# Score banks, product banks and the copy of the values in a two-layer attention kernel

## The diff under test

In full iterations the scores use a ring of three banks: the two score banks and the bank that held the weighed context. The scores of a pair then wait for one head of the pair before, not two. The weighed context uses the second bank of the turned probabilities, and the second half of a turn waits until that context is emptied. The three product banks become one ring for the products of both engines. The copy of the first layer's values from PSUM moves from VectorE to ScalarE. Many jobs change their place in the schedule of the filling and full iterations; the draining schedule stays. `score_bank`, `weigh_bank` and `bank_of` are the functions that give the banks.

```diff
--- before.py
+++ after.py
@@ -35,9 +35,9 @@
 BLOCKED = {(s, q) for s in "ABC" for q in range(QUADS)}
 
 
-DVE_JOBS = {"xT": 1, "cT": 1, "q": 4, "v": 4, "kc": 1, "wo": 1,
+DVE_JOBS = {"xT": 1, "cT": 1, "q": 4, "kc": 1, "wo": 1,
             "qs": 1, "ks": 1, "vs": 1, "os": 1, "qc": 1, "oc": 1, "hd": 1, "y": 1}
-ACT_JOBS = {"k": 4, "vc": 1, "x1T": 1, "x2T": 1, "x3T": 1, "h": 3}
+ACT_JOBS = {"k": 4, "v": 4, "vc": 1, "x1T": 1, "x2T": 1, "x3T": 1, "h": 3}
 
 
 
@@ -129,32 +129,39 @@
     late = [job("os", 0, "c")] * bool(carried)
     head = [dma("k", "C"), job("x1T"), job("mask")]
     after = {
-        ("A", 0): late + [job("ks"), dma("save k", "B"), ln("ln1")],
-        ("A", 1): [dma("k", "B"), job("qs"), dma("save q", "B")],
-        ("A", 2): [dma("q", "B"), job("x2T"), job("v", 0)],
-        ("A", 3): [job("qc"), dma("save q", "C"), job("k", 2), job("q", 2)],
+        ("A", 0): late + [dma("save k", "B"), job("ks"), dma("save q", "B")],
+        ("A", 1): [dma("k", "B"), job("qs"), ln("ln1"), job("v", 0)],
+        ("A", 2): [job("x2T"), dma("q", "B"), job("q", 2), job("qc"), io("value_c")],
+        ("A", 3): [job("k", 2), dma("save q", "C"), job("v", 1)],
         ("A", 4): [dma("q", "C"), job("oc"), job("vs")],
-        ("A", 5): [io("value_c"), ln("ln2"), job("v", 1)],
+        ("A", 5): [ln("ln2")],
         ("B", 0): [job("x3T"), job("v", 2)],
-        ("B", 1): [job("hd"), job("h", 0), res("res3", 0)],
-        ("C", 0): [job("h", 1), res("res3", 1)],
-        ("C", 1): [job("q", 3), res("res2", 0)],
-        ("B", 2): [job("h", 2), res("res2", 1)],
-        ("B", 3): [job("k", 3), res("res1", 0)],
-        ("A", 6): [half("y"), res("res1", 1)],
-        ("A", 7): [job("y"), res("res0", 0)],
-        ("C", 2): [io("load"), job("v", 3), ln("ln3")],
-        ("C", 3): [io("store"), job("kc")],
-        ("B", 4): [job("vc")],
-        ("B", 5): [io("save_c"), job("xT")],
-        ("B", 6): [job("cT")] + [half("wo")] * closed,
+        ("B", 1): [res("res3", 0), res("res3", 1), job("h", 0)],
+        ("C", 0): [job("hd")],
+        ("C", 1): [job("h", 1), job("q", 3), res("res2", 0), res("res2", 1)],
+        ("B", 2): [],
+        ("B", 3): [res("res1", 0), job("k", 3), job("h", 2)],
+        ("A", 6): [half("y"), res("res1", 1), res("res0", 0)],
+        ("A", 7): [],
+        ("C", 2): [job("y")],
+        ("C", 3): [io("load"), job("kc")],
+        ("B", 4): [job("v", 3), io("save_c"), io("store"), job("vc")],
+        ("B", 5): [job("xT"), job("cT"), ln("ln3")],
+        ("B", 6): [half("wo")] * closed,
         ("B", 7): [job("wo")] * closed,
-        ("C", 4): [ln("ln0"), job("q", 0, "x")] * closed,
-        ("C", 5): [job("k", 0, "x")] * closed,
-        ("C", 6): [job("q", 1, "x")] * closed,
+        ("C", 4): [job("k", 0, "x")] * closed,
+        ("C", 5): [job("q", 0, "x")] * closed,
+        ("C", 6): [job("q", 1, "x"), ln("ln0")] * closed,
         ("C", 7): [job("k", 1, "x")] * closed,
     }
 
+    if present == {"x", "a"}:
+
+        after = {place: [x for x in jobs if x[1:3] not in (("res0", 0), ("load", 0))] for place, jobs in after.items()}
+        after["A", 0] = [job("k", 1)] + after["A", 0]
+        head += [res("res0", 0), io("load")]
+    if present == {"x"}:
+        first = first[:3]
     steps += here(head)
     line = Line(steps, carried, blocked)
     for o in order:
...
@@ -272,7 +280,7 @@
         make = last_schedule if "m4" in self.present else schedule
         self.steps = make(*(() if make is last_schedule else (self.present,)), carried, self.blocked)
         self.pairs = [s for s in self.steps if s[0] == "S"]
-        self.banks = [s for s in self.steps if s[0] == "J" and s[1] in DVE_JOBS]
+        self.banks = [s for s in self.steps if s[0] == "J" and s[1] != "mask"]
 
         self.by_blocks = (before.by_blocks if before else []) + [
             (name, p // 2) in self.blocked for _, name, p, _ in self.pairs if p % 2 == 0]
...
@@ -389,8 +397,7 @@
         ps_s = [bank("ps_s0"), bank("ps_s1")]
         ps_t = [bank("ps_t0"), bank("ps_t1")]
         ps_av = bank("ps_av")
-        ps_gd = [bank("ps_gd0"), bank("ps_gd1")]
-        ps_ga = bank("ps_ga")
+        ps_g = [bank("ps_g0"), bank("ps_g1"), bank("ps_g2")]
         two = lambda t: t[:, :].rearrange("p (a n) -> p a n", a=2)
 
         w_in = {n: sem("w_in_" + n) for n in ("bias0", "bias_v", "bo0", "out0", "attn1", "mlp", "small", "mask")}
@@ -456,13 +463,9 @@
         def jobs_of(name):
             return DVE_JOBS.get(name) or ACT_JOBS[name]
 
-        ring = {**{n: (lambda s: s[0] == "J" and s[1] in DVE_JOBS) for n in DVE_JOBS},
-                **{n: (lambda s: s[0] == "J" and s[1] in ACT_JOBS) for n in ACT_JOBS}}
-
         def bank_of(body, step):
-            if step[1] in ACT_JOBS:
-                return ps_ga
-            return ps_gd[(body.base[1] + body.banks.index(("J",) + step[1:])) % 2]
+
+            return ps_g[(body.base[1] + body.banks.index(("J",) + step[1:])) % 3]
 
         LN_AFTER = {"wo": "ln0", "os": "ln1", "oc": "ln2", "y": "ln3"}
         LN_ROWS = {"ln0": ("g0", "b0"), "ln1": ("g1", "b1"), "ln2": ("g2", "b2"), "ln3": ("g3", "b3")}
@@ -472,6 +475,16 @@
 
         def place(p):
             return 4 * (p // 4) + 2 * (p % 2) + (p // 2) % 2
+
+        def score_bank(body, step, e):
+
+            if body.full:
+                return (ps_s + [ps_av])[(2 * body.place(step) + e) % 3]
+            return ps_s[e]
+
+        def weigh_bank(body):
+
+            return ps_t[1] if body.full else ps_av
 
         def bodies():
             body = None
...
@@ -646,7 +660,7 @@
         @block.tensor
         def _(pe):
             def wait_bank_free(body, step):
-                past = body.earlier(step, 2 if step[1] in DVE_JOBS else 1, ring[step[1]])
+                past = body.earlier(step, 3, lambda s: s[0] == "J" and s[1] != "mask")
                 if past:
                     (_, name, i, _), b = past
                     pe.wait_ge(taken[name], count(b, jobs_of(name), i + 1))
@@ -770,11 +784,16 @@
                 past = body.earlier(step, 1, lambda x: x[0] == "S")
                 if past:
                     (_, s0, p0, _), b0 = past
-                    pe.wait_ge(masked[s0], count(b0, HEADS, 2 * p0 + 2))
+
+                    same = body.full and (body.pairs.index(step) or body.before.full)
+                    pe.wait_ge(masked[s0], count(b0, HEADS, 2 * p0 + (1 if same else 2)))
+                if body.full and not body.before.full and step == body.pairs[0]:
+                    _, s0, quad0, _ = weighing = [x for x in body.before.steps if x[0] == "W"][-1]
+                    pe.wait_ge(ctx_out[s0], count(body.before.batch(weighing), QUADS, quad0 + 1))
                 for t in range(TT):
                     for e in range(2):
                         r = slice(HALF * e, HALF * (e + 1))
-                        last = nc.tensor.matmul(two(ps_s[e])[:, t, :], q[r, t * P:(t + 1) * P], k[r],
+                        last = nc.tensor.matmul(two(score_bank(body, step, e))[:, t, :], q[r, t * P:(t + 1) * P], k[r],
                                                 start=True, stop=True)
                         if t == TT - 1:
                             last.then_inc(scored[s], 1)
@@ -789,6 +808,13 @@
                     pe.wait_ge(copied_first, 2 * body.turned_so(quad, False) + e + 1)
                 elif quad:
                     pe.wait_ge(copied_second, 2 * (quad - 1) + e + 1)
+                if e == 1:
+                    last = [x for x in body.steps[:body.steps.index(step)] if x[0] == "W"]
+                    if last and body.full:
+                        pe.wait_ge(ctx_out[last[-1][1]], count(body.batch(last[-1]), QUADS, last[-1][2] + 1))
+                    elif not last and body.before and body.before.full:
+                        last = [x for x in body.before.steps if x[0] == "W"]
+                        pe.wait_ge(ctx_out[last[-1][1]], count(body.before.batch(last[-1]), QUADS, last[-1][2] + 1))
                 for kt in range(TT):
                     for qt in range(TT):
                         last = nc.tensor.transpose(two(ps_t[e])[:, kt, qt * P:(qt + 1) * P],
@@ -822,6 +848,7 @@
                     pe.wait_ge(taken["vs"], count(b, 1, 1))
                 else:
                     pe.wait_ge(v_loaded, count(b, 16, 16))
+                ps = weigh_bank(body)
                 past = body.earlier(step, 1, lambda x: x[0] == "W")
                 if past:
                     (_, s0, quad0, _), b0 = past
@@ -831,14 +858,14 @@
                         for kt in range(TT):
                             for e in range(2):
                                 h = 4 * (quad % 2) + 2 * j + e
-                                last = weighted(two(ps_av)[e * DH0:(e + 1) * DH0, j, :],
+                                last = weighted(two(ps)[e * DH0:(e + 1) * DH0, j, :],
                                                 v0[:, kt, h * DH0:(h + 1) * DH0], j, e, kt)
                 else:
```

(23 more changed lines are left out.)

## What the kernel has to compute

```python
q, k, v = x @ Wq + bq, ctx @ Wk + bk, ctx @ Wv + bv            # 256 -> 16 heads x 64
x = layernorm(attention(q, k, v, mask_bf0) @ Wo + bo + x)
x = layernorm(x + attention(x, x, x, mask_ik1) @ o_w + o_b)    # 16 heads x 16
x = layernorm(x + attention(x, ctx, ctx) @ co_w + co_b)        # 16 heads x 16
x = layernorm(x + relu(x @ lin1_w + lin1_b) @ lin2_w + lin2_b)
```

## The kernel as it stood

| | before |
|---|---|
| time, median of 3 | 1893.57 us (1890.61 to 1894.02) |
| profiled execution | 1884.11 us, span 1882.4 us |
| TensorE busy | 1739.3 us, 92% |
| VectorE busy | 1304.5 us, 69% |
| ScalarE busy | 1197.7 us, 64% |
| GpSimd busy | 986.1 us, 52% |
| granted TensorE clock, mean | 0.987 |

### Its profile

How to read it: one execution, slowest core, us unless ns; L and a number is a source line. 1 busy time by engine, 2 the same in 40 slices (tenths; PEclk the granted TensorE clock), 3 DMA queues, 4 the chain that set the end, 5 groups by cost and what they waited for, 6 DMA issues and landing times.

```text
span 1882.4 us, 37642 instructions
## 1 busy us (share of the span) xinstructions
PE 1739.3 (92%) x11456; PEld 1298.9 (69%) x11456; DVE 1304.5 (69%) x5194; ACT 1197.7 (64%) x3985; POOL 986.1 (52%) x1030
## 2 busy tenths in 40 slices
PE   7799999999999999999999999999999999998887
PEld 5666677676766767677676776767677676776565
DVE  4365777686867768676777768778676877757863
ACT  3264676666666676766666676666766666666752
POOL 3143555646555464655546464555646555454842
PEclk9999999999999999999999999999999999999989
DMA  7421416575665857566575756757576675703110
GB/s 156 116 91 64 141 64 218 159 248 167 207 214 165 264 168 237 168 201 227 164 259 162 222 174 197 243 161 260 147 229 196 189 244 164 225 29 124 68 57 12
DMA packets 223174, 319.97 MB, mean 170 GB/s; under 512 B 31488, under 2 KB 192000, under 8 KB 214784
## 3 DMA queue, kind: packets, MB, share of 16 engines
q1 hardware_dynamic: 219856, 317.55, 54.1%
q10 hardware_dynamic: 3120, 0.01, 0.1%
HBM read 166.49 MB, written 151.00 MB: 169 GB/s over the span
## 4 chain that ended last, share of the span: by engine, by line
PE 53%; DVE 17%; DMA 13%; SPq 6%; ACT 5%; issue 5%; POOL 0%; DVEq 0%; POOLq 0%; ACTq 0%
PE ps_gd L657 22%; PE ps_ga L657 9%; PE ps_s L777 7%; PE ps_t L794 7%; PE ps_av L817 7%; DMA p_kept<-blocks 6%; DVE prob L1076 5%; DMA prob_b<-p_kept 4%; ACT prob L899 3%; SPq L570 3%; SPq L553 3%; DVE blocks L1099 2%; DMA k_parts_B<-k_hl 2%; DVE res_ln L1052 2%; DVE stats_ln L1037 2%
## 5 line engine op out<-in xcount | busy, mean ns | idle before, releaser
L1201 POOL TENSOR_TENSOR prob<-prob,recip 128x512 f32<-128x512 f32 x768 | 786.3, 1045 | 729.4 <-DVE recip L1087 725.0
L899 ACT ACTIVATE prob<-prob,ext 128x256 f32<-128x256 f32 x1536 | 757.7, 499 | 45.0 <-DVE ext L1076 42.8
L909 ACT ACTIVATE prob_t<-ps_t 128x512 f32<-128x512 f32 x384 | 227.0, 595 | 388.4 <-PE ps_t L794 387.2
L794 PE MATMUL ps_t<-ident,prob 128*128 128x128 f32 x1920 | 305.7, 284 | 5.3 <-DVE prob_b L1108 5.1
L899 ACT ACTIVATION_READ_ACCUMULATOR prob<-prob,ext 128x1 f32 x1536 | 295.0, 192 | 0.0
L794 PEld LDWEIGHTS ps_t<-ident,prob 128*128 128x128 f32 x1920 | 219.4, 142 | 89.7 <-issue 44.0
L1076 DVE CUSTOM_DVE_ANT_0 prob<-ps_s,mask_a 128x256 f32<-128x256 f32 x512 | 186.7, 421 | 117.0 <-PE ps_s L777 113.3
L1076 DVE CUSTOM_DVE_ANT_0 prob<-ps_s,mask_b 128x256 f32<-128x256 f32 x512 | 186.7, 420 | 85.3 <-PE ps_s L777 84.4
L1076 DVE CUSTOM_DVE_ANT_0 prob<-ps_s,zero 128x256 f32<-128x256 f32 x512 | 185.9, 419 | 69.7 <-PE ps_s L777 69.7
L1099 DVE STREAM_TRANSPOSE blocks<-prob 128x512 f32<-128x512 f32 x288 | 185.3, 681 | 7.7 <-DMA p_kept<-blocks 7.3
L777 PE MATMUL ps_s<-k_ctx,q 64*128 64x256 f32 x1024 | 145.5, 402 | 12.2 <-DVE ext L1076 7.6
(11 more groups left out here) (98 smaller groups left out, 2779.4 us busy)
## 6 DMA issues: line engine op xcount, KB each, us to landing
p_kept<-blocks SPq DMA_DIRECT2D x576, 128.0 KB, 2.4
prob_b<-p_kept SPq DMA_DIRECT2D x144, 512.0 KB, 3.4
k_parts_C<-k_hl SPq DMA_DIRECT2D x64, 256.0 KB, 4.5
k_parts_B<-k_hl SPq DMA_DIRECT2D x64, 256.0 KB, 2.8
k_B<-k_parts_B SPq DMA_DIRECT2D x16, 1024.0 KB, 6.3
q_parts_B<-q_hl SPq DMA_DIRECT2D x64, 256.0 KB, 6.4
q_B<-q_parts_B SPq DMA_DIRECT2D x16, 1024.0 KB, 5.4
q_parts_C<-k_hl SPq DMA_DIRECT2D x64, 256.0 KB, 6.6
```

What stands on the lines that cost most here:

```text
L794: last = nc.tensor.transpose(two(ps_t[e])[:, kt, qt * P:(qt + 1) * P], src[:, e, qt, kt * P:(kt + 1) * P], ident[:, :])
L899: last = nc.scalar.activation(tile, tile, ACT.Exp, bias=ext[:, slot, e, t:t + 1], scale=-1.0, accum_out=sums[:, slot, e, t:t + 1])
L909: nc.scalar.activation(prob_t[:, e], two(ps_t[e]), ACT.Copy).then_inc(copied_second, 1)
L1201: nc.gpsimd.tensor_tensor(rows, rows, recip[:, slot, e].unsqueeze(2) .to_broadcast([P, TT, TOK]), ALU.mult).then_inc(normed[s], 1)
```

## Forecast, written ahead of the run

The prediction took TensorE to bound the kernel and summed 22 (third score bank) + 4 (value copies) + 8 (spread and product ring) - 12 (context waits) = 22 us off 1893.6, about 1872 us, range 1848 to 1895.

## Measured

New time over old: 0.968, so faster.

The changed kernel takes 1831.75 us (median of 4 runs, 1824.38 to 1843.96) against 1893.8 us before (1890.61 to 1896.29): 62 us less, a ratio of 0.968 with a 95% interval of 0.9625 to 0.9734. It is faster, and by nearly three times what was forecast.

The account below looks back on a forecast made before the run.

Parts of the forecast that it names:

- TensorE bounds the kernel: From 400 to 600 us TensorE is busy 187 of 200 us; only its idle time, 6%, can be won.
- the third score bank: Scores wait for only the first head of the previous pair: 0.84 us off each mean wait, 22 us over twelve iterations.
- score waits: TensorE's score matmuls held by VectorE: 29.8 us in 1100 us, mean 1.4 us, of which some 18 us go.
- the spread of jobs and the ring of product banks: Jobs moved to places short of filler and three product banks in one ring may win 8 us of remaining waits.
- reload waits: TensorE's weighing held by the reload of turned blocks: 20.3 us in 1100 us, with no gain of its own forecast.
- VectorE drains the scores earlier without the value copies: 64 value copies of about 0.68 us leave VectorE for ScalarE, so scores drain a little earlier: 4 us won.
- the turns wait for the context and the output product waits longer: Second transposes wait for the context's emptying, and the output product has less cover for it: 12 us lost.
- The way to end slower: Twelve turns per iteration each wait 0.3 us for ScalarE's context emptying: 43 us lost, about 1915 us; slower given 0.15.

## Looking back

### Why the prediction missed

The main cause of the gain is the order of the jobs, and the prediction gave it 8 us together with the ring of product banks. With the old order put back the changed kernel took 1864.7 us instead of 1831.8, so 33 of the 62 us hang on the order; with the two score banks put back it took 1839.5 us, 8 us more. In the kernel before, moving one block of VectorE work (the last normalization, 3 us, with the store of its result) away from the drain of the scores took 34 us off by itself. Putting the jobs of the first six of 24 places into the new order took 25.5 us off by itself. The three score banks by themselves took 20 us. These three don't add up, since the first and the last act on the same wait.

- That TensorE bounds the kernel and only its idle time can be won: right in the main. In the full iterations its waits went from 71.7 to 28.9 us, and its busy time only from 1254.0 to 1246.7 us. Of these 7.3 us, 5.6 lie in one product that ran at a granted clock of 0.50 behind four of the waits of 2.07 us in the kernel before.
- That the third score bank takes 0.84 us off a score wait, 22 us in all: right as a mechanism. The wait of 2.07 us at one place of each iteration became 1.39 us in the kernel before with the banks alone. That is 0.68 us less, since the two passes of 0.42 us that it saves start 0.34 us apart. The score waits fell by 16.8 us and the time by 20 us. As a part of this change the bank was worth only 8 us by the medians, within the noise.
- That the spread of jobs and the ring of product banks win 8 us: this is the step that failed. The term was mis-sized, with 33 us measured for the order in its place. The score waits were read as a sum with a mean of 1.4 us, and only the bank was asked what it does to them, not where they stood. Each iteration had one of 2.07 us, behind a normalization in VectorE's list, and moving that normalization removed it whole: score waits went from 36.0 to 11.1 us with the banks of before. The 21.6 us of reload waits were named and not costed. They fell to 8.3 us in the changed kernel and to 3.2 us with the first six places alone in the new order, and they were 30.9 us in the changed kernel with the old order.
- That VectorE drains the scores earlier without the value copies, 4 us: wrong in the new order. With the copy put back on VectorE the changed kernel took 1831.3 us, no more than 1831.8. VectorE's 30 us of added work fell into its idle time. In the old order the copy's move took 0.28 us off the score wait at one place of each iteration, 3.4 us in twelve.
- That the turns wait for the context and the output product waits longer, 12 us: right in kind, smaller in size. The output product's wait went from 11.5 to 13.4 us; a turn waited for the context once in twelve iterations, for 2.2 us; the scores waited once for a bank that held the context, 0.8 us. That is 4.9 us.
- The way to end slower, a loss of 0.3 us at each turn behind four exponentials, didn't come about: that one wait of 2.2 us is all that the turns show.

Left open: what the single ring of three product banks does alone. The kernel before with the score banks alone took 1875.4 us, and with the ring and the copy added it took 1864.7 us, but the intervals of the two ratios (0.9871 to 0.993 and 0.981 to 0.9922) overlap. Open too is how much of the gain comes through the clock. Of the 62 us the profiled executions account for 51. The one of before was 10 us quicker than its median and had a mean granted clock of 0.987, where the median of eighteen others was 0.982. That the long waits lower the clock in those others as well would fit the traces, but none of them was traced. So the 34, 25.5 and 20 us above, all against the median of before, may each hold some us of the clock; between profiled executions they are 18, 18 and 14 us.

### What to carry to other kernels

Before costing a wait by its mean, place its occurrences in the iteration: one that comes back at the same place with the same length is made by what stands ahead of its releaser in that engine's list, and moving that work may remove the whole wait, where another buffer only takes off the part that it buffers. In a list that all engines share, keep long blocks of work (here 3 us of normalization) away from the drains that the bounding engine needs next, and look at the DMA queue the same way: what stands ahead of a reload delays it. An engine's load below the bound (here VectorE at 73 to 75%) told nothing of whether it held TensorE up. And compare the granted clock of two executions before you put their difference down to waits alone.

### What the runs showed of the hardware

- The copy of 128x512 float32 from PSUM took 598 ns on ScalarE in the kernel after. On VectorE it took a median of 653 ns in the kernel before.
- TensorE's granted clock can fall behind a wait of a few us. In the full iterations of the eight profiled executions it fell to 0.50 (1.2 of 2.4 GHz) 21 times, for some 3.5 us each, every time right behind a wait of TensorE, of 2.04 to 3.33 us. Not every such wait brought a fall: of the twelve of 2.07 us in the kernel before, four did. The product of the cross values behind them took 3.0 to 3.5 us per eight matmuls instead of 1.89.
- Executions of one kernel differ along with that clock. The kernel before gave 1877.41 us at a mean granted clock of 0.988 and 1899.7 us at 0.981; the changed kernel gave 1824.38 us at 0.991 and 1843.96 us at 0.984.
- Four passes over 128x256 float32 in PSUM on VectorE, of 0.42 us each, started 0.34 us apart, so two of them cost 0.68 us and not 0.84.
